# Reordering the preparation around attention, with idle matrix products and single-tile expert results

**Trace summary.** One profiled execution on the slowest core, in us unless ns is written; L12 is line 12 of the kernel. 1 busy time (PEld: TensorE's weight loads), 2 busy tenths in 40 slices (PEclk: granted clock), 3 DMA queues, 4 the chain that ended last, 5 costly groups with the idle time before them and its releaser, 6 DMA issues.

```text
span 599.8 us, 9503 instructions
## 1 busy us (share of the span) xinstructions
PE 510.6 (85%) x3228; PEld 377.8 (63%) x3228; DVE 416.2 (69%) x1224; ACT 266.4 (44%) x461; POOL 214.9 (36%) x235
## 2 busy tenths in 40 slices
PE   6859797998999998989999998987988995756793
PEld 3648696775556554545647887866747953554693
DVE  4987849439787796687764786969646737883581
ACT  4873142214666663656685253443312307830230
POOL 1260635330222221122242443644650642156054
PEclk9998899998999997889999998989999998655998
DMA  6140566523425225112418043222012130111210
GB/s 204 30 140 5 190 177 162 180 82 120 143 83 160 84 76 159 54 55 81 138 51 317 8 154 101 69 80 94 22 42 76 41 96 2 37 58 36 78 34 27
DMA packets 42207, 56.16 MB, mean 94 GB/s; under 512 B 5842, under 2 KB 22768, under 8 KB 41904
## 3 DMA queue, kind: packets, MB, share of 16 engines
q1 hardware_dynamic: 40112, 51.73, 27.7%
q0 software_dynamic: 2048, 3.83, 1.9%
HBM read 40.77 MB, written 15.07 MB: 93 GB/s over the span
## 4 chain that ended last, share of the span: by engine, by line
PE 48%; DVE 25%; issue 11%; ACT 7%; POOL 5%; DMA 3%; POOLq 0%; SPq 0%; DVEq 0%; ACTq 0%
PE ps L1327 7%; PE ps L1296 6%; PE ps L1181 6%; PE ps L1312 5%; PE ps L1183 5%; PE ps L1182 5%; PE ps L1256 4%; DVE xn L816 4%; PE ps L1412 2%; DVE tile_max L920 2%; PE ps L1299 2%; PE ps L1199 2%; DVE xl L831 2%; DVE stats L802 1%; ACT sil L641 1%
## 5 line engine op out<-in xcount | busy, mean ns | idle before, releaser
L920 DVE TENSOR_REDUCE tile_max<-ps 128x4 f32<-128x512 f32 x160 | 101.5, 683 | 31.6 <-PE ps L1299 16.6
L641 ACT ACTIVATE sil<-ps 128x512 f32<-128x512 f32 x72 | 43.0, 598 | 91.1 <-PE ps L1183 89.2
L1181 PE MATMUL ps<-xh,wuh 128*128 128x512 f32 x144 | 63.6, 442 | 16.2 <-DVE act L907 9.1
L658 ACT ACTIVATE arena_f<-ps 128x512 f32<-128x512 f32 x112 | 61.6, 599 | 30.1 <-PE ps L1312 29.7
L1296 PE MATMUL ps<-arena_r,qrow 128*128 128x512 f32 x160 | 67.8, 436 | 4.2 <-DVE tile_max L920 3.2
L1312 PE MATMUL ps<-arena_r,krow 128*128 128x512 f32 x160 | 70.7, 454 | 0.8 <-issue 0.8
L536 POOL TENSOR_TENSOR xs<-veps,mhalf 128x4 f32<-128x4 f32 x24 | 26.1, 1087 | 107.1 <-DVE veps L809 106.9
L1183 PE MATMUL ps<-xl,wuh 128*128 128x512 f32 x144 | 58.4, 406 | 0.0
L1182 PE MATMUL ps<-xh,wul 128*128 128x512 f32 x144 | 58.0, 403 | 0.0
L554 POOL TENSOR_SCALAR_AFFINE_SELECT arena_f<-arena_f 128x512 f32<-128x512 f32 x32 | 20.4, 636 | 99.6 <-ACT arena_f L658 99.6
L1442 PE MATMUL ps<-maskb,identb 128*128 128x512 bf16 x188 | 46.5, 407 | 5.1 <-ACT mgb L619 5.1
(11 more groups left out here) (202 smaller groups left out, 1195.7 us busy)
## 6 DMA issues: line engine op xcount, KB each, us to landing
xf<-cw_rows SPq DMA_DIRECT2D x44, 256.0 KB, 3.9
cwb_own<-cw_rows SPq DMA_DIRECT2D x20, 256.0 KB, 4.0
arena_f<-in_w SPq DMA_DIRECT2D x2, 2048.0 KB, 10.5
qrow<-q_rows SPq DMA_DIRECT2D x16, 192.0 KB
arena_r<-k_rows SPq DMA_DIRECT2D x64, 48.0 KB
krow<-k_rows SPq DMA_DIRECT2D x16, 192.0 KB
arena_r<-q_rows SPq DMA_DIRECT2D x64, 48.0 KB
disp<-empty SPq DMA_DIRECT2D x2, 1056.0 KB, 8.6
```

What stands on the lines that cost most here:

```text
L641: sc.activation(sil[:, n % 2, :], GU[n % 2][:, 0, :], ACT.Silu).then_inc(silu_done, 1)
L658: sc.activation(pt[k][:, :, P * (t - k):P * (t - k) + P], src, ACT.Exp, scale=DH ** -0.5).then_inc(exp_done, 1)
L920: v.tensor_reduce(tile_max[g % 2][:, t, k, :], src, X, ALU.max).then_inc(max_done, 1)
L1181: pe.matmul(dst, ah, bh, start=start, stop=False)
```

**Old kernel.**

| what | value |
|---|---|
| median of 3 runs | 601.73 us (601.44 to 608.84) |
| the profiled execution, its time | 601.49 us |
| the profiled execution, its span | 599.8 us |
| TensorE busy (matrix products) | 510.6 us, 85% |
| VectorE busy | 416.2 us, 69% |
| ScalarE busy | 266.4 us, 44% |
| GpSimd busy | 214.9 us, 36% |
| chain that ended last | TensorE 48%, VectorE 25%, issue 11%, ScalarE 7%, GpSimd 5%, DMA 3% |

**Computes.**

```python
x = x + 0.5 * L0_ffn(layernorm(x))     # 16 gated experts of width 64, 4 chosen, plus a shared one
x = x + L0_attn(layernorm(x))          # causal, 16 heads of 8
x = x + 0.5 * L0_ffn(layernorm(x))
x = x + 0.5 * L1_ffn(layernorm(x))     # 8 experts of width 512, one chosen, 256 tokens each
x = x + L1_attn(layernorm(x))          # recurrence h = a*h + b along the tokens
x = x + 0.5 * L1_ffn(layernorm(x))
...
def _L1_ffn_ref(x, wg, w1, b1, w2, b2):
    gates = softmax(xt @ wg); expert_idx = argmax(gates)
    ...
    h = relu(einsum('ecm,emh->ech', disp, w1) + b1[:, None, :])
    eo = einsum('ech,ehm->ecm', h, w2) + b2[:, None, :]
    out = eo.reshape(E * C, M)[slot] * gate_val[:, None]
```

**Modification.** In attention the transposes of the second batch go from step 8 to step 3, and the wait of the first score product is split over products 0, 4 and 5. The first batch of the second feed-forward is prepared in steps 100 to 139 instead of 94 to 118. The two changes of later stages: the expert stages hold their down products in three banks by tile and their results in eight buffers, VectorE takes each result one round sooner, after the ReLU of the next expert, tile by tile, and normalises rows further ahead; and idle products are put ahead of ten operations of the recurrent stage, where GpSimd's order changes in one place.

```diff
+EO_BUFS = 8
+ET = CAP // P
...
-        eos = [act[:, i, 0:CAP].rearrange("p (t d) -> p t d", d=P) for i in range(2)]
+        eo = [act[:, i // 4, P * (i % 4):P * (i % 4) + P] for i in range(EO_BUFS)]
...
-        TRB = [ps[:, 4 + i, :] for i in range(2)]
+        DB = [ps[:, 4 + i, 0:P] for i in range(3)]
...
+                if name == "T" and (n, rest) in ((0, UN * HG - 5), (1, 0)):
+                    n, rest = 1, n
...
-        front("at", NU - 60, ST_F1, 0, [(-6, "S"), (-3, "A"), (-2, "T"), (8, "R"), (9, "r0"), (10, "r1"), (11, "r2"), (13, "r3"),
-                                        (15, "r4"), (18, "W")])
+        front("at", NU - 60, ST_F1, 0, [(0, "S"), (4, "A"), (7, "T"), (17, "R"), (19, "r0"), (23, "r1"), (27, "r2"), (31, "r3"),
+                                        (36, "r4"), (39, "W")])
...
-        RG_POOL = ("P0 P1 P2 P3 o0 o1 D0 D1 D2 o2 D3 D4 D5 o3 D6 D7 D8 D9 D10 D11 D12 D13 D14 D15")
+        RG_POOL = ("P0 P1 P2 P3 o0 o1 D0 o2 D1 D2 D3 D4 D5 o3 D6 D7 D8 D9 D10 D11 D12 D13 D14 D15")
...
             def collect(m):
...
-                    pool.wait_ge(eo_done, E1 * m + e + 1)
                     pool.wait_ge(eo_idx, E1 * m + e + 1)
-                    for t in range(CAP // P):
-                        n = CAP // P * e + t
+                    for n in range(ET * e, ET * e + ET):
+                        pool.wait_ge(eo_done, NT * m + n + 1)
...
                 def result(e):
-                    n = E1 * m + e
-                    v.wait_ge(dn1, n + 1)
-                    if n >= 2:
-                        v.wait_ge(eo_out[e % 2], 32 * (n // 2))
-                    for t in range(CAP // P):
-                        x = xd[:, CAP // P * e + t, :]
-                        ins = v.scalar_tensor_tensor(eos[e % 2][:, t, :], TRB[e % 2][:, P * t:P * t + P],
-                                                     x[:, R_GATE:R_MEAN], x[:, 0:P], ALU.mult, ALU.add)
-                    ins.then_inc(eo_done, 1)
...
+                    settle()
+                    for t in range(ET * e, ET * e + ET):
+                        n = NT * m + t
+                        v.wait_ge(dn1, n + 1)
+                        if n >= EO_BUFS:
+                            v.wait_ge(eo_out[n % EO_BUFS], 16 * (n // EO_BUFS))
+                        x = xd[:, t, :]
+                        v.scalar_tensor_tensor(eo[n % EO_BUFS], DB[n % 3], x[:, R_GATE:R_MEAN], x[:, 0:P],
+                                               ALU.mult, ALU.add).then_inc(eo_done, 1)
...
-                rows_in(0)
-                for e in range(-1, E1 + 2):
+                norm_rows(0)
+                norm_rows(1)
+                for e in range(-1, E1 + 1):
                     if e + 1 < E1:
...
-                    if e + 2 < E1:
-                        rows_in(e + 2)
-                    if e >= 2:
-                        settle()
-                        result(e - 2)
+                        if e + 3 < E1:
+                            norm_rows(e + 3)
+                        tokens_and_bias(e + 1)
                     if 0 <= e < E1:
                         relu(e)
+                    if e >= 1:
+                        result(e - 1)
...
                 if i == 0:
                     pe.wait_ge(mul_done, NF)
+                if i == 4:
                     pe.wait_ge(wt_read, B)
+                if i == 5:
                     pe.wait_ge(y_read, B)
...
-                    ("XT", 0, 0): 48, ("T", ST_RG, 0): 56, ("T", ST_RG, 1): 8, ("XT", 1, 0): 34}
+                    ("XT", 0, 0): 48, ("T", ST_RG, 0): 56, ("T", ST_RG, 1): 8, ("YT", ST_RG, 0): 22,
+                    ("T", ST_M1, 0): 12, ("R1", ST_M1, 0): 6, ("R1", ST_M1, 1): 2, ("C", ST_M1, 1): 5, ("T", ST_M1, 2): 13,
+                    ("R1", ST_M1, 2): 2, ("C", ST_M1, 2): 5, ("T", ST_M1, 3): 2, ("R1", ST_M1, 3): 6, ("C", ST_M1, 3): 5,
+                    ("XT", 1, 0): 34}
...
+                if op == ("YT", ST_RG, 0):
+                    pe.wait_ge(rg_tanh, 2)
+                if op == ("T", ST_M1, 0):
+                    pe.wait_ge(rg_tanh, 2 * B - 2)
```

More of the change, by code:

```diff
@@ L205, in build @@
         d_hi, up1, ha, hb, dn1, eo_done = (sem(n) for n in ("d_hi", "up1", "ha", "hb", "dn1", "eo_done"))
-        eo_out = [sem(f"eo_out{i}") for i in range(2)]
+        eo_out = [sem(f"eo_out{i}") for i in range(EO_BUFS)]
         gat = [sem(f"gat{b}") for b in range(B)]
@@ L515, in _ @@
                                  disp[m][CAP * e:CAP * e + CAP, :].rearrange("(t p) d -> p t d", p=P)).then_inc(in_xd[e], 16)
-                for i in range(2):
-                    sp.wait_ge(eo_out[i], 16 * NT // 2 * (m + 1))
+                for i in range(EO_BUFS):
+                    sp.wait_ge(eo_out[i], 16 * NT // EO_BUFS * (m + 1))
                 if m == 0:
@@ L569, in collect @@
                 for e in range(E1):
-                    pool.wait_ge(eo_done, E1 * m + e + 1)
                     pool.wait_ge(eo_idx, E1 * m + e + 1)
-                    for t in range(CAP // P):
-                        n = CAP // P * e + t
+                    for n in range(ET * e, ET * e + ET):
+                        pool.wait_ge(eo_done, NT * m + n + 1)
                         pool.indirect_dma_start(
                             out=tok_out[m], out_offset=bass.IndirectOffsetOnAxis(ap=idx_t[:, n:n + 1], axis=0),
-                            in_=eos[e % 2][:, t, :], in_offset=None,
-                            bounds_check=B * S - 1, oob_is_err=False).then_inc(eo_out[e % 2], 16)
+                            in_=eo[n % EO_BUFS], in_offset=None,
+                            bounds_check=B * S - 1, oob_is_err=False).then_inc(eo_out[n % EO_BUFS], 16)
             def besides(key, i):
@@ L733, in relu @@
                     if n >= 2:
-                        sc.wait_ge(dn1, n - 1)
+                        sc.wait_ge(dn1, ET * (n - 1))
                     for c in range(2):
@@ L1056, in relu @@
                     if n >= 2:
-                        v.wait_ge(dn1, n - 1)
+                        v.wait_ge(dn1, ET * (n - 1))
                     for c in range(2, HC):
@@ L1063, in result, with norm_rows @@
                 def result(e):
-                    n = E1 * m + e
-                    v.wait_ge(dn1, n + 1)
-                    if n >= 2:
-                        v.wait_ge(eo_out[e % 2], 32 * (n // 2))
-                    for t in range(CAP // P):
-                        x = xd[:, CAP // P * e + t, :]
-                        ins = v.scalar_tensor_tensor(eos[e % 2][:, t, :], TRB[e % 2][:, P * t:P * t + P],
-                                                     x[:, R_GATE:R_MEAN], x[:, 0:P], ALU.mult, ALU.add)
-                    ins.then_inc(eo_done, 1)
-                def rows_in(e):
-                    n = slice(CAP // P * e, CAP // P * (e + 1))
+                    settle()
[7 more added lines that the diff above has]
+                                               ALU.mult, ALU.add).then_inc(eo_done, 1)
+                def norm_rows(e):
                     v.wait_ge(in_xd[e], 16 * (m + 1))
@@ L1078, in rows_in @@
                         v.wait_ge(misc, at["XT", m - (e < 2), (e - 2) % E1] + 1)
-                    for t in range(CAP // P):
-                        x = xd[:, CAP // P * e + t, :]
+                    for t in range(ET):
+                        x = xd[:, ET * e + t, :]
                         ins = v.tensor_scalar(xe[e % 2][:, t, :], x[:, 0:P], x[:, R_MEAN:R_RSTD], x[:, R_RSTD:ROW],
@@ L1083, in rows_in, with tokens_and_bias @@
                     ins.then_inc(xe_done, 1)
+                def tokens_and_bias(e):
+                    n = slice(ET * e, ET * (e + 1))
                     v.tensor_copy(idx_t[:, n], xd[:, n, R_TOK]).then_inc(eo_idx, 1)
-                    for t in range(CAP // P):
-                        x = xd[:, CAP // P * e + t, :]
+                    for t in range(ET):
+                        x = xd[:, ET * e + t, :]
                         did(v.scalar_tensor_tensor(x[:, 0:P], b2s[:, e, :], x[:, R_GATE:R_MEAN], x[:, 0:P],
                                                    ALU.mult, ALU.add))
-                rows_in(0)
-                for e in range(-1, E1 + 2):
+                norm_rows(0)
+                norm_rows(1)
+                for e in range(-1, E1 + 1):
                     if e + 1 < E1:
@@ L1187, in free_bank @@
                 if k == first_rg:
-                    pe.wait_ge(eo_done, E1)
+                    pe.wait_ge(eo_done, NT)
                 if k >= first_rg + 4 and op[0] != "XT":
@@ L1405, in D1 @@
                 pe.wait_ge(hb, n + 1)
-                if n >= 2:
-                    pe.wait_ge(eo_done, n - 1)
                 if n == 0:
                     pe.wait_ge(in_w2, 16)
-                for t in range(CAP // P):
+                for t in range(ET):
+                    k = ET * n + t
+                    if k >= 3:
+                        pe.wait_ge(eo_done, k - 2)
                     for c in range(HC):
```

(6 more changed lines are left out.)

**Effect.** New time over old: 0.974, so faster.

The changed kernel takes 587.42 us (median of 6 runs, 584.65 to 594.83), the kernel before 601.43 us beside it. The ratio is 0.974, with a 95% interval of 0.9682 to 0.9798: 2.6% faster, about 15.6 us (the ratio is of the fast runs alone and leaves out the one at 594.83 us; the two medians differ by 14.0 us). The profiled run took 586.93 us with a span of 584.9 us, 14.9 us less than the span before.

What follows compares the result with a forecast made beforehand. TensorE was taken to bound attention and be mostly idle in the recurrent stage; 3 + 0.7 + 4 + 3.4 = 11 us, of which 10 were taken, gave 591.7 us, between 586.5 and 598.5.

Steps and rivals of the forecast that it cites:

- 3 us in all: Attention, 230 to 240 us: three steps for normalisation and spread routing remove about 2 us idling and half the lost clock.
- the normalisation one step ahead of the transposes: Attention, 230 to 240 us: second feed-forward's first batch normalised, transposed one step later, beside last attention batch's keys and values.
- The start of attention, "under 1 us": Start of attention: earlier transposes and split waits together gain under 1 us, entered as 0.7 in the sum.
- The recurrent stage, 4 us: Recurrent stage: idle products hold the clock; transposes and router products return some 5 us, 1 us overhangs, net 4 us.
- The fear that the idle products start at half clock and stay there: Recurrent stage: 80 idle products need 32 us against gaps of about 18; time about 609 us; 0.03 for slower.
- The expert stages, 1.7 us each: Both expert stages: earlier results, single tiles and eight buffers give about 1.7 us each, 3.4 us together.
- the store that ends at 592.94 us: End of second expert stage: taken as the last store, which could then end near 591.4 us.

**Why the prediction was right in kind and too small.**

The forecast was 591.7 us, a gain of 10 us, with a range of 586.5 to 598.5 us and a time within 2% the likeliest. Measured were 587.42 us, near the lower end of that range, and by the ratio of 0.974 a gain of 2.6%, about 15.6 us. The main cause of the measured gain, and about half of it, is the later, wider preparation of the second feed-forward's first batch during attention: alone, it makes the kernel 1.35% faster (ratio 0.9865, interval 0.9836 to 0.9894), about 8.1 us, and without it the rest of the change brings 1.06%, about 6.4 us. That rest was not split by runs of its own: what is said below of its parts is read from traces.

- **The mis-sized term: "3 us in all" for the preparation.** This step failed: it measured 8.1 us. The forecast took one window of 10 us, with a granted clock of 0.66, and counted about 2 us of waiting and half of the lost clock there (its own figures, 2 us and half of the 3.4 us that 10 us at 0.66 lose, make 3.7). The low clock reached on to 265 us. There were three gaps of TensorE (2.35, 1.40 and 1.36 us) for VectorE, and half clock after each; over 226 to 270 us the granted clock averaged 0.84, so about 44 x 0.16 = 7 us of TensorE's pace were gone. With idle products (matrix products without use) put into these gaps, and nothing moved, attention got 5.1 us shorter in the trace and the kernel 0.92% faster (interval 0.52 to 1.31%); with the preparation moved, attention got 8.5 us shorter. So about 5 us of attention are the clock and, by subtraction, 3.4 us the waits; these two figures come from one trace each. The granted clock of that stretch came back whole, to 1.00, and not by half.
- **The cause within the preparation was half named.** The forecast blamed chiefly the normalisation one step ahead of the transposes. Moved alone, normalisation and transposes bring 0.41% (2.5 us), routing moved alone 0.77% (4.7 us). The routing, packed into ten steps on the engine that also makes the row maxima, cost at least as much; their intervals (0.1 to 0.71% and 0.52 to 1.02%) overlap.
- **The start of attention, "under 1 us".** The first score product comes 1.5 us sooner: before, TensorE waited 1.05 us for VectorE's last addition of the feed-forward, and with the split waits it doesn't (a wait of 1.05 to 1.15 us is in the traces of all five kernels with the single wait, and in none of the three with the split one). The earlier transposes themselves show no gain: from the first score to the first product with the values it is 19.9 us before and 19.8 after. A wait of 2.20 us of TensorE for the transposed rows is replaced by one of 2.30 us for the queries. This was read from traces, and not run alone.
- **The recurrent stage, 4 us: near, with luck in it.** The trace of the changed kernel gives 3.6 us, with router products of a batch at 1.47 instead of 2.7 us. Two other traces with the same recurrent stage (the old preparation put back, and 50 idle products ahead of the second expert stage) give 2.1 and 2.0 us. The fear that the idle products start at half clock and stay there came true in one stretch of the changed kernel's trace (0.50 from 515 to 520 us): 13 of them behind it took 3.19 us, and the same 13 took 5.59 and 4.76 us in the two other traces.
- **The expert stages, 1.7 us each: right for the first (2.0 us), wrong for the second (0.4 us).** The idle products ahead of the second stage ran at full clock, ended 3.4 us before the rows came, and the clock fell. With 50 instead of 34 of them the stage got 1.4 us shorter in the one trace taken, and the whole kernel, at 585.49 us, stayed within its spread. The gain of one stage had shortened the cover of the next. The forecast also took the store that ends at 592.94 us for the last; in the trace before another starts at 593.25 us.
- **Given back, and not foreseen:** the second feed-forward takes 1.5 us longer. In both traces TensorE idles 2.1 us there and runs at half clock soon after. Before, half clock follows that gap at once (0.57 from 362 to 366 us), and the next routing weights, which VectorE makes, are there when TensorE needs them. After, TensorE stays at full clock, waits 1.61 us for these weights, and half clock falls behind that wait (0.57 from 356 to 360 us). With the preparation alone moved, with routing alone moved and with idle products in the gaps, the same stretch took 141.9, 141.9 and 142.3 us instead of 137.8, and the waits for routing weights in it 2.5, 2.7 and 3.5 us instead of 0.4. No run was made to change this, so its cause stays open.

The Trainium skill, in "TensorE: Matmul & The Clock Gate" (section "What's actually happening"), says that "the default state is throttled, and activity releases the throttle." The traces agree: with idle products in the gaps the granted clock of 226 to 270 us was 1.00 instead of 0.84.

The same page of the Trainium skill (section "HAM oscillation — how this bites in real kernels") describes a loop in which each wait also makes the products after it run at half rate. The trace of the kernel before agrees, with a wait for VectorE in place of the page's wait for DMA: the 2.35 us wait stood ahead of a granted clock of 0.57 from 235 to 240 us, and of 0.66 over 230 to 240 us. It does not hold for every wait here: in the changed kernel with the old preparation put back, one gap of three was followed by a fall.

**What to carry to other kernels.**

A wait of TensorE in a stretch that is otherwise full can cost more than itself: look behind each gap for the granted clock, over the whole crowded stretch and not in one window, and count both. Here it paid to spread work for a later stage thin on the engine that the matrix products wait for, with some steps between a producer and the transposes that need it. Where nothing can be moved, idle products in the gap bring back the clock's share alone (here about 5 of attention's 8.5 us), and their number has to be set again when what runs ahead of them gets faster. Check the stage behind as well: here part of what attention gained was lost in the second feed-forward.

**What the runs showed of the hardware.**

Half clock after a gap is not certain. The changed kernel with the old preparation has the same three gaps (2.36, 1.40 and 1.36 us) as the kernel before, yet in its trace the clock fell after one of them and not after the others; and its times spread from 593.2 to 599.82 us. A gap of 2.30 us at 138 to 140 us of the changed kernel was followed by no fall at all. So one trace of such a kernel shows one draw, and a change of some microseconds needs repeated runs beside its trace.

The mean granted clock of an execution does not rank these kernels. It was 0.921 to 0.935 in 18 runs of the kernel before, 0.927 to 0.939 with the new preparation alone, and 0.951 to 0.971 with the rest of the change alone; yet the new preparation brought 8.1 us and the rest 6.4. Most of that clock came back in the recurrent stage (0.56 from 510 to 540 us before, 0.89 there with the rest of the change alone), where TensorE is idle much of the time: before, it is busy for 37.88 of the 60 us from 500 to 560 us.
